# Softmax denominators of two chunks in one group of 32-wide column tiles, and part of the context sums on GpSimd

## The edit

All of it is in the first layer.

- The tile sums of chunks 2u and 2u + 1 are made together, in one group of four 32-wide column tiles (chunk by head), in TensorE's order right behind the context of chunk 2u. `den` holds both chunks, 64 partitions each. The sum waits until the tiles of both chunks are added and both denominators of the group before are inverted.
- The context product uses four 32-wide column tiles (half of a head's columns, head) in place of two of 64. The rows of `wo` are loaded in the order that this gives.
- ScalarE takes one logarithm for two chunks, in place, and writes the inverse of a chunk in two exponentials of 64 partitions. The inversion of the chunks 2u stands ahead of both exponentials of the scores in its step, that of the chunks 2u + 1 between the two.
- TensorE makes scores two chunks ahead in place of one; `e` has six tiles in place of four, `both` holds two chunks.
- The first chunk of a row block is normalised straight into `ctxT`, with no copy. In the first pair, from the second row block on, GpSimd adds to the context in place of VectorE.
- Normalising, adding and the smaller jobs of VectorE and ScalarE come one chunk later. `make_rstd` moves from GpSimd to ScalarE, `xr` becomes a ring of two pairs of row tiles, and x for the residual is loaded into `o`; centring is spread over seven chunks in place of six.

```diff
+    CHUNKS = B * C_B
+    SLOTS = 6
...
-        e = sb("a_e", [P, 2 * JC, 2, IW], F32)
+        e = sb("a_e", [P, SLOTS, 2, IW], F32)
...
-        both = sb("a_both", [P, 2, IW], F32)
+        both = sb("a_both", [P, 2, 2, IW], F32)
...
+        def slot(at):
...
+        def on_pool(ch):
+            b, pr, c = place(ch)
+            return pr == 0 and c >= NCH
...
+            def add_tiles(ch):
...
+                s = slot(JC * ch)
+                pool.wait_ge(den_made, ch // 2 + 1)
                 pool.wait_ge(p_ready, JC * (ch + 1))
-                nc.gpsimd.tensor_tensor(both[:], e[:, s, :, :], e[:, s + 1, :, :],
+                nc.gpsimd.tensor_tensor(both[:, ch % 2, :, :], e[:, s, :, :], e[:, s + 1, :, :],
                                         ALU.add).then_inc(both_ready, 1)
+            def add_part(ch):
+                pool.wait_ge(normed, ch + 3)
+                if ch % NCH > 1:
+                    pool.wait_ge(*added(ch - 1))
+                nc.gpsimd.tensor_tensor(columns(ch), columns(ch), part[:, ch % 2, :], ALU.add).then_inc(ctx_pool, 1)
...
+            for ch in range(CHUNKS):
+                b, pr, c = place(ch)
+                if ch >= 4 and (ch - 4) % NCH and on_pool(ch - 4):
+                    add_part(ch - 4)
+                add_tiles(ch)
...
-            def invert(ch, c):
...
-                act.wait_ge(ctx_added, ch + 1)
-                act.wait_ge(den_made, ch + 2)
-                nc.scalar.activation(part[:, c % 2, :], den[:], ACT.Ln).then_inc(ln_ready, 1)
-                act.wait_ge(ln_ready, ch + 2)
-                nc.scalar.activation(part[:, c % 2, :], part[:, c % 2, :], ACT.Exp, scale=-1.0).then_inc(inverse_ready, 1)
...
+            def take_log(unit):
+                act.wait_ge(den_made, unit + 2)
+                nc.scalar.activation(den[:], den[:], ACT.Ln).then_inc(ln_ready, 1)
+                act.wait_ge(ln_ready, unit + 1)
+            def invert(ch):
+                if ch >= 2:
+                    if (ch - 2) % NCH:
+                        act.wait_ge(*added(ch - 2))
+                    else:
+                        act.wait_ge(normed, ch + 1)
+                src = den[(ch % 2) * D:(ch % 2 + 1) * D, :]
+                for half in range(2):
+                    last = nc.scalar.activation(part[half * D:(half + 1) * D, ch % 2, :], src, ACT.Exp, scale=-1.0)
+                last.then_inc(inverse_ready, 1)
...
+                if ch % 2 and ch >= 3:
+                    take_log((ch - 3) // 2)
+                    invert(ch - 3)
+                if ch < CHUNKS:
+                    make_p(JC * ch)
+                if ch % 2 == 0 and ch >= 4:
+                    invert(ch - 3)
+                if ch < CHUNKS:
+                    make_p(JC * ch + 1)
+                if 2 <= ch < CHUNKS + 2:
+                    behind(ch - 2)
...
-            def normalise(ch, c):
...
-                dve.wait_ge(p_used, 2 * JC + JC * (ch + 1))
+            def normalise(ch):
+                b, pr, c = place(ch)
+                dve.wait_ge(p_used, SLOTS + JC * (ch + 1))
                 dve.wait_ge(inverse_ready, ch + 1)
-                nc.vector.tensor_tensor(part[:, c % 2, :], num[:, c % 2, :], part[:, c % 2, :],
-                                        ALU.mult).then_inc(normed, 1)
...
-            def add_part(ch, pr, c):
...
-                cols = ctxT[:, pr, (c // NCH) * IW:(c // NCH + 1) * IW]
+                first = c % NCH == 0
+                if first and pr == 0 and b:
+                    dve.wait_ge(behind_ready, j_wo(b) + 2 * (c // NCH) + 2)
+                to = columns(ch) if first else part[:, ch % 2, :]
+                nc.vector.tensor_tensor(to, num[:, ch % 2, :], part[:, ch % 2, :], ALU.mult).then_inc(normed, 1)
+            def add_part(ch):
                 dve.wait_ge(normed, ch + 3)
-                if c % NCH == 0:
-                    nc.vector.tensor_copy(cols, part[:, c % 2, :]).then_inc(ctx_added, 1)
-                else:
-                    dve.wait_ge(ctx_added, ch + 2)
-                    nc.vector.tensor_tensor(cols, cols, part[:, c % 2, :], ALU.add).then_inc(ctx_added, 1)
+                if ch % NCH > 1:
+                    dve.wait_ge(*added(ch - 1))
+                nc.vector.tensor_tensor(columns(ch), columns(ch), part[:, ch % 2, :], ALU.add).then_inc(ctx_dve, 1)
...
+            def step(ch):
+                if ch < CHUNKS:
+                    dve.wait_ge(both_ready, ch + 1)
+                    c = ch % C_PR
                     for i in range(JC):
-                        clip(JC * (c0 + c) + i, ib, (JC * c + i) % NT)
-                    if c >= 3:
-                        if pr == 0 and not first and k == 3:
-                            dve.wait_ge(behind_ready, j_wo(b) + 2 * ib + 2)
-                        add_part(c0 + c - 3, pr, c - 3)
-                    elif pr == 1:
-                        add_part(c0 + c - 3, 0, C_PR + c - 3)
-                    elif not first:
-                        add_part(c0 + c - 3, 1, C_PR + c - 3)
-                    if c >= 2 or pr or not first:
-                        normalise(c0 + c - 2, c)
-                    if c:
-                        behind(b, pr, (c - 1) // NCH, (c - 1) % NCH, first, nxt)
-                    elif pr:
-                        behind(b, 0, IB - 1, NCH - 1, first, nxt)
-                    elif not first:
-                        behind(b - 1, 1, IB - 1, NCH - 1, False, True)
-            def batch(b, first, nxt):
-                attend(b, 0, first, nxt)
-                attend(b, 1, first, nxt)
+                        clip(JC * ch + i, c // NCH, (JC * c + i) % NT)
+                if 4 <= ch and (ch - 4) % NCH and not on_pool(ch - 4):
+                    add_part(ch - 4)
+                if 3 <= ch < CHUNKS + 3:
+                    normalise(ch - 3)
+                if 2 <= ch < CHUNKS + 2:
+                    behind(ch - 2)
...
+            def apply(ch):
+                b, pr, c = place(ch)
                 pe.wait_ge(normed, ch + 1)
                 for i in range(JC):
                     jt = (JC * c + i) % NT
                     pe.wait_ge(p_ready, JC * ch + i + 1)
-                    for hd in range(2):
-                        last = nc.tensor.matmul(num[hd * D:(hd + 1) * D, c % 2, :],
-                                                v[:, jt, pr * P + hd * D:pr * P + (hd + 1) * D],
-                                                e[:, jt % (2 * JC), hd, :], start=(i == 0), stop=(i == JC - 1))
+                    for g in range(4):
+                        half, hd = divmod(g, 2)
+                        d0 = pr * P + hd * D + half * DH
+                        last = nc.tensor.matmul(num[g * DH:(g + 1) * DH, ch % 2, :], v[:, jt, d0:d0 + DH],
+                                                e[:, slot(JC * ch + i), hd, :], start=(i == 0), stop=(i == JC - 1))
                     last.then_inc(p_used, 1)
 
-            def total(ch, c):
-                pe.wait_ge(both_ready, ch + 3)
-                pe.wait_ge(ln_ready, ch + 1)
-                for hd in range(2):
-                    last = nc.tensor.matmul(den[hd * D:(hd + 1) * D, :], ones[:], both[:, hd, :],
+            def total(unit):
+                pe.wait_ge(both_ready, 2 * unit + 5)
+                if unit:
+                    pe.wait_ge(inverse_ready, 2 * unit)
+                for g in range(4):
+                    last = nc.tensor.matmul(den[g * DH:(g + 1) * DH, :], ones[:, 0:DH], both[:, g // 2, g % 2, :],
                                             start=True, stop=True)
                 last.then_inc(den_made, 1)
 
...
+            scores(0)
+            scores(1)
+            for ch in range(CHUNKS):
+                if ch + 2 < CHUNKS:
+                    scores(ch + 2)
+                apply(ch)
+                if ch % 2 == 0:
+                    total(ch // 2)
+                behind(ch)
```

More of the change, by code:

```diff
@@ L41, in layer0 @@
     D = F // 4
+    DH = D // 2
     PAIRS = F // (2 * D)
@@ L56, in layer0 @@
     C_B = PAIRS * C_PR
+    CHUNKS = B * C_B
+    SLOTS = 6
+    RING = 2
     S_K, S_Q = 8 * 16, 4 * 16
@@ L108, in layer0 @@
         x_in = sem("a_x_in")
-        xr_in = sem("a_xr_in")
+        xr_in = [sem(f"a_xr_in{k}") for k in range(RING)]
+        o_in = sem("a_o_in")
+        beta_added = sem("a_beta_added")
+        pair_done = sem("a_pair_done")
         x1_stored = sem("a_x1_stored")
@@ L157, in rows_of, with place, added, columns @@
             return dram[bass.ds(b, 1), :, :].rearrange("a (t p) f -> p (a t) f", p=P)
-        def slots(ch_in_pair):
-            return 2 * (ch_in_pair % 2)
+        def slot(at):
+            return at % SLOTS
+        def place(ch):
+            b, rest = divmod(ch, C_B)
+            pr, c = divmod(rest, C_PR)
+            return b, pr, c
+        def on_pool(ch):
+            b, pr, c = place(ch)
+            return pr == 0 and c >= NCH
+        def added(ch):
+            mine = on_pool(ch)
```

(226 more changed lines are left out.)

59 lines of the change are left out of this document (15 added, 44 removed).

## What the kernel has to compute

```python
scores = einsum('bhnd,bhjcd->bhnjc', q, kc) / sqrt(64)      # kc: k in 8 chunks of 256
scores = clip(scores, -10.0, 10.0)
scores = where(mask == 0, -10.0, scores)                    # mask: adj_matrix, in chunks
attn = softmax(scores, axis=-1)                             # over the 256 of a chunk
ctx = einsum('bhnjc,bhjcd->bhnd', attn, vc)                 # summed over the 8 chunks
out = layernorm(ctx @ Wo.T + bo + x) * gamma + beta
```

## Baseline

| what | before |
|---|---|
| time, median of three runs | 4662.58 us (4662.5 to 4664.87) |
| the profiled execution, its own time / its span | 4662.8 / 4660.9 us |
| TensorE busy over the span (share) | 4468.8 us (96%) |
| VectorE / ScalarE / GpSimd busy | 3771.8 / 2367.0 / 1430.5 us |
| TensorE busy in the stretch 1000 to 2000 us | 969.96 us, granted clock 1.00 |
| VectorE / ScalarE / GpSimd busy in that stretch | 778.62 / 636.38 / 485.88 us |
| TensorE's waits from 400 to 2600 us, for GpSimd's tile sums / for VectorE's clips | 27.8 us in 48 / 26.8 us in 36 |

### Its profile

The page is one execution under the profiler, slowest core; times in us unless marked ns, Lnnn a source line. Parts: engine busy times, 40 slices in busy tenths (PEclk is TensorE's granted clock), DMA queues, the critical chain, the costliest instruction groups (busy, mean ns, idle before and its releaser), DMA issues. The chain is left out here.

```text
span 4660.9 us, 65774 instructions
## 1 busy us (share of the span) xinstructions
PE 4468.8 (96%) x25648; PEld 1624.2 (35%) x25648; DVE 3771.8 (81%) x4291; ACT 2367.0 (51%) x3922; POOL 1430.5 (31%) x693
## 2 busy tenths in 40 slices
PE   6999999999999999999999999689999999999999
PEld 3334234334333333433423423233333333333332
DVE  7776886886886887787787687768989889898898
ACT  6685585585576567567568558433232222323220
POOL 1454455455445445445445445400000000000000
PEclk9999999999999999999999999889999999999999
DMA  7001011021020120120110101220221202112011
GB/s 275 17 12 46 19 46 46 1 64 46 1 64 17 30 64 15 31 64 1 46 53 11 28 23 41 75 64 19 83 66 36 73 19 78 56 42 83 19 56 28
DMA packets 243988, 216.13 MB, mean 46 GB/s; under 512 B 140896, under 2 KB 212960, under 8 KB 237536
## 3 DMA queue, kind: packets, MB, share of 16 engines
q1 hardware_dynamic: 243680, 211.92, 15.8%
HBM read 123.54 MB, written 38.01 MB: 35 GB/s over the span
## 5 line engine op out<-in xcount | busy, mean ns | idle before, releaser
L284 POOL TENSOR_TENSOR a_both<-a_e 128x1024 f32<-128x1024 f32 x512 | 1215.2, 2374 | 1527.2 <-ACT a_e L348 959.7
L348 ACT ACTIVATE a_e<-a_e 128x1024 f32<-128x1024 f32 x1024 | 1081.8, 1057 | 930.9 <-DVE a_e L466 893.1
L466 DVE SCALAR_TENSOR_TENSOR a_e<-a_sc,a_limit 128x1024 f32<-128x1024 f32 x1024 | 1202.1, 1215 | 151.4 <-PE a_sc L684 149.1
L1214 DVE SCALAR_TENSOR_TENSOR b_p<-b_r,b_q,b_mask 128x2048 f32<-128x2048 f32 x512 | 1184.0, 2344 | 152.0 <-PE b_den L1406 141.5
L694 PE MATMUL a_num<-a_e,a_v 128*64 128x512 f32 x4096 | 991.8, 605 | 7.1 <-DVE a_part L474 7.1
L1402 PE MATMUL b_num<-b_p,b_u 128*32 128x512 f32 x8192 | 979.6, 596 | 18.3 <-DVE b_p L1214 18.3
L683 PE MATMUL a_sc<-a_q_st,a_kh_st 128*128 128x512 f16 x2048 | 779.1, 380 | 38.5 <-DVE a_e L466 31.9
L684 PE MATMUL a_sc<-a_q_st,a_kl_st 128*128 128x512 f16 x2048 | 776.2, 379 | 0.0
L704 PE MATMUL a_den<-a_both,a_ones 128*64 128x512 f32 x2048 | 530.2, 596 | 33.5 <-POOL a_both L284 33.2
L1406 PE MATMUL b_den<-b_p,b_g 128*32 128x512 f32 x4096 | 534.2, 593 | 0.0
L1402 PEld LDWEIGHTS b_num<-b_p,b_u 128*32 128x32 f32 x8192 | 246.0, 110 | 562.0 <-issue 532.9
(11 more groups left out here) (128 smaller groups left out, 3130.0 us busy)
## 6 DMA issues: line engine op xcount, KB each, us to landing
b_r<-s_rows SPq DMA_DIRECT2D x32, 1024.0 KB, 6.7
a_kh_st<-a_k_hi SPq DMA_DIRECT2D x128, 128.0 KB, 2.3
a_kl_st<-a_k_lo SPq DMA_DIRECT2D x128, 128.0 KB, 2.3
a_xr<-x SPq DMA_DIRECT2D x8, 2048.0 KB, 15.2
b_hv<-x SPq DMA_DIRECT2D x32, 512.0 KB, 5.6
b_xr<-x SPq DMA_DIRECT2D x32, 512.0 KB, 4.1
out<-b_xr SPq DMA_DIRECT2D x32, 512.0 KB, 3.9
a_h<-x SPq DMA_DIRECT2D x7, 2048.0 KB, 8.6
```

Of the source, the lines that this page charges most:

```text
L284: nc.gpsimd.tensor_tensor(both[:], e[:, s, :, :], e[:, s + 1, :, :], ALU.add).then_inc(both_ready, 1)
L348: nc.scalar.activation(slot, slot, ACT.Exp, scale=float(D) ** -0.5).then_inc(p_ready, 1)
L466: nc.vector.scalar_tensor_tensor(e[:, jt % (2 * JC), :, :], sc[:, 2 * (jt % 2):2 * (jt % 2) + 2, :], -EDGE, spread(limit[:, jt % NT, ib * ...
L1214: nc.vector.scalar_tensor_tensor(p[:, jt % PB, :], r[:, n, :], q[:, n, jt:jt + 1], mask[:, jt, :], ALU.max, ALU.mult).then_inc(p_ready, 1)
```

## Timing with the edit

Run time went up by 5.6%.

The changed kernel takes 4922.73 us (median of four runs, 4920.67 to 4923.41) against 4662.83 us for the kernel before (median of four, one more run than above): 1.0556 of the time before, 95% interval 1.0537 to 1.0574, so 260 us slower. The profiled execution took 4923.38 us, its span is 4921.6 us.

What follows compares the result with a forecast made beforehand. TensorE was taken to bound the first layer, with the second unchanged. A new wait of 307 us less 220 us saved gives 87 more, less 20 of old waits: 4662.6 + 87 - 20 = 4730 us, range 4670 to 4785.

Steps and rivals of the forecast that it cites:

- the right side: Whole kernel: slower than before, chance 0.85, against faster 0.10 and same 0.05.
- The saving: First layer's tile sums on TensorE: one group for two chunks removes 0.86 us per two chunks, 220 us.
- The wait where nothing else disturbs: TensorE before the new tile sum: stands from 3.58 us until the second inverse at 4.8 us, 1.2 us per group.
- The wait over all groups: TensorE before the new tile sums, all 256 groups of the first layer: 1.2 x 256 = 307 us more.
- TensorE's clock: TensorE in the first layer: no term for a clock change; the 220 us were taken off in full.
- The old waits: First layer, TensorE's waits for GpSimd and VectorE, 55 us: lighter VectorE and deeper buffers take back 20 us.

## Afterwards

### Why the forecast had the right side and too small a size

The main cause is the place of one piece of work in ScalarE's order. The new group of tile sums overwrites denominators that ScalarE must first have inverted; it makes the second of those inverses behind an exponential of scores which TensorE made just before, so TensorE waited for its own newest scores to travel through VectorE (the clip) and ScalarE (the exponential, then the inverse). With only that inversion moved ahead, to the end of the step before, the kernel took 4529.12 us in place of 4922.73; the kernel before took 4662.83.

- **The saving: right.** The forecast was 0.86 us per two chunks, 220 us. With the early inversion, and with VectorE finishing the rows of the batch before ahead of its work on the next projection, the kernel took 4413.36 us, 249 us under the kernel before. TensorE was busy 237 us less there (4231.7 for 4468.8 us), the tile sums 267.8 for 530.2 us and the context products 986 for 992.
- **The wait where nothing else disturbs: right.** The forecast had the inverse at hand 4.8 us after the start of the newest scores, and so a wait of 1.2 us per group. In a row block where VectorE has little else to do the sum started 4.86 us after them and had waited 1.10 us, which would be 282 us over 256 groups. That alone eats the saving.
- **The wait over all groups: mis-sized, and this is the step that failed.** 1.2 x 256 = 307 us was forecast, and the profile shows 453.8 us. The forecast took the clip to start 1.16 us after its scores everywhere. Where VectorE centres and finishes the rows of the batch before, 41 sums waited 3.57 to 5.44 us, 185 us together; two of their clips were seen to start 4.43 and 5.21 us after their scores. All of a late clip now lands on TensorE, since the sum hangs on the newest scores.
- **Why the clips were late.** The operation that finishes a tile of rows on VectorE reads two tensors in SBUF. It took 0.48 us in the median in the kernel before and 1.38 us in the changed one. In one late group two of them took 2.92 us together, and each ended 0.28 us after the GpSimd operation that ran beside it (a tile sum, then an addition of beta). Two runs show how much hung on it. With the finishing operations ahead of VectorE's work on the next projection they took 477 ns and the kernel 4778.94 us, 144 us less. With GpSimd's context additions given back to VectorE the kernel took 4984.57 us, so it is not that part of GpSimd's work that costs. The Trainium skill ("SBUF — State Buffer", section "Who interferes with whom") says that a VectorE instruction with two SBUF inputs contends with a GpSimd instruction that reads SBUF, and that the one which comes second is blocked. The trace agrees for the finishing operation; the clips, which take their scores from PSUM, keep 1.21 us in the same stretch.
- **TensorE's clock: a term put at nothing, the second step that failed.** The forecast took the 220 us off at an unchanged clock; TensorE's busy time fell by 121 us. Behind each of the 28 longest waits, 4.35 to 5.44 us, a group of sums took 1.93 or 1.94 us in place of 1.07, and behind one of 5.13 us the granted clock was 0.50 from 1772.9 to 1777.0 us, the lower of its two levels (1.2 GHz). In a stretch of 75 us with late groups the mean was 0.86; from 600 to 1000 us it was 0.97, before the change 1.00. The lower clock holds most of the missing busy time: with 0.03 of the clock missing and half of it missing at the lower level, 6% of the time passed at half speed, some 190 of the layer's 3100 us, in which an estimated 90 us were lost. Line by line, the sums, the scores and the projections were busy 89 us longer than the same instructions were in the kernel of 4413.36 us. The Trainium skill ("TensorE: Matmul & The Clock Gate", Part 1) says that the array falls to 1.2 GHz when it is idle and rises with work. The trace agrees: the clock was 0.50 behind the wait of 5.13 us, 1.00 again from 1778.2 to 1780.0 us, with TensorE at work, and stayed at 1.00 where TensorE stood still for 1.10 us per group.
- **The old waits: undersized, and for another reason.** 20 us were taken back because the lighter VectorE and the deeper buffers would loosen them. The 65 us of waits for GpSimd and for clips went nearly all, to 4.7 us, but only hidden behind the new wait: in the kernel of 4413.36 us, without it, they were 60.9 us.

Together: 381 us more of idle TensorE and 121 us less of busy make the 260 us. The forecast had 307 - 20 = 287 and 220. So the mis-sized wait, less the old waits that it hid, and the busy time that did not go are about equal parts of the 193 us by which the forecast was short: 94 and 99. How much each late clip owes to GpSimd's operations and how much to the order of VectorE's work was not taken apart. An estimate from one late group: its clip was 3.3 us late, and the two finishing operations took 2.92 us in place of 0.87, so some 2 us would be the blocking and the rest the order.

### What to carry to other kernels

When two results are gathered into one accumulator that has no second buffer, look at what its overwriting waits for, and walk the consumer's program order back: if the release stands behind work on the producer's newest output, the producer waits for a whole round trip in each group. Cost such a wait at its worst stretch, not at its quietest, because what used to be slack for the engines in between is then handed straight to the bottleneck. Moving the release ahead of the newest work is worth trying before the change is judged: here it turned a loss of 260 us into a gain of 133 (4662.51 - 4529.12).

### What the runs showed of the hardware

- A waiting TensorE costs more than the wait: behind a wait of 5.13 us the next group of sums and the projection after it took 1.94 and 3.49 us in place of 1.07 and 1.98, at a granted clock of 0.50. Behind the 13 waits of 3.57 to 4.12 us the sums took anything from 1.06 to 1.94 us.
- An exponential over 64 partitions and 512 columns took 591 ns, reading PSUM. Over 128 partitions and the same columns a logarithm reading PSUM took 583 ns, and the exponential of the kernel before, which read SBUF, 630 ns: halving the partitions saved ScalarE next to nothing.
- VectorE's operation that finishes 128 x 256 elements, with two tensors read from SBUF, took 471 to 1522 ns within one run of the changed kernel. With another place in VectorE's order it took 474 to 481 ns, and with that place and the early inversion 468 to 2586 ns. The long ones seen in the timeline ran while GpSimd was adding tensors in SBUF, and two of them ended 0.28 us after GpSimd's.
